# A graph and feed-forward layer on one core: three edits to its last stage

### Which function is being tuned?

```python
x = x + relu(gat(layernorm(x)) + gnn_bias)      # attention over the edges, self loops included
xq, xs = mx_quantize(layernorm(x))              # blocks of 32, each on a 6-bit grid with one scale
wq, ws = mx_quantize(weight)                    # weight is 1024 x 1024
x = x + (xq * xs) @ (wq * ws).T + ffn_bias
```

### What does the change do?

In the last stage, for tiles from the fourth on (t >= EARLY = 3), the own row is scaled by ScalarE with another factor and added to `acc` in one VectorE operation of 1024 columns (`add_own`) where the kernel before had four of 256 columns; the ratio of each head and the Relu move to four ScalarE operations (`mix`), and `x` is then added by a plain sum. The two bias matmuls of a tile go; ScalarE writes the scaled bias into the PSUM tile (`set_bias`) before the 48 matmuls add to it, and four matmuls at the start of the stage open the PSUM buffers. The orders of VectorE, ScalarE and TensorE change: TensorE multiplies tiles 0 and 1 directly after it has transposed each, and from tile 2 on keeps the old order. The two loads of a tile share a semaphore, and a store of `acc` waits until the store before it has landed.

```diff
@@ -1708,8 +1708,9 @@
 
     x, ffn_bias, out, d_own = (g[k] for k in ("x", "ffn_bias", "out", "d_own"))
     ident, self_num, wdT, acc, zsum, tables = (g[k] for k in ("ident", "self_num", "wdT", "acc", "zsum", "tables"))
-    xp_inverse, wd_scale, wd_inverse = g["xp_inverse"], g["wd_scale"], g["wd_inverse"]
+    xp_scale, xp_inverse, wd_scale, wd_inverse = g["xp_scale"], g["xp_inverse"], g["wd_scale"], g["wd_inverse"]
     LAST = TILES - 1
+    EARLY = 3
     XN = 3
     ctx = ExitStack()
     with ctx:
@@ -1726,8 +1727,9 @@
         xr = [sb(f"xr{j}", [P, D]) for j in range(2)]
         own_row = [sb(f"own_row{j}", [P, D]) for j in range(2)]
         lin = [sb(f"lin{j}", [P, D]) for j in range(2)]
-        bias3 = sb("bias3", [3, D], BF16)
-        ones3 = sb("ones3", [3, P], BF16)
+        bias_row = sb("bias_row", [P, D])
+        bias_scale = sb("bias_scale", [P, 1])
+        self_k = sb("self_k", [P, TILES, HEADS])
         stats = sb("fstats", [P, 2, 6])
         mv = [sb(f"fmv{j}", [P, 2]) for j in range(2)]
         std = [sb(f"fstd{j}", [P, 1]) for j in range(2)]
@@ -1739,9 +1741,11 @@
         tr_ps = [ps(f"ftr_ps{j}", [P, D]) for j in range(2)]
         mm_ps = [ps(f"fmm_ps{j}", [P, D]) for j in range(2)]
 
-        bias3_in = sem("bias3_in")
-        x_in = [sem(f"fx_in{j}") for j in range(2)]
-        own_in = [sem(f"own_in{j}") for j in range(2)]
+        bias_in = sem("bias3_in")
+        rows_in = [sem(f"rows_in{j}") for j in range(2)]
+        own_added = sem("own_added")
+        mix_done = sem("mix_done")
+        bias_set = sem("bias_set")
         ratios_ready = sem("ratios_ready")
         own_scaled = sem("own_scaled")
         x1_ready = sem("x1_ready")
@@ -1758,32 +1762,36 @@
         low_ready = sem("flow_ready")
         mm_done = sem("fmm_done")
         lin_ready = sem("lin_ready")
-        x1_out = [sem(f"x1_out{j}") for j in range(2)]
+        x1_out = sem("x1_out")
         stored = [sem(f"stored{j}") for j in range(2)]
         dve_own = sem("dve_own4")
         block = ctx.enter_context(nc.Block())
         spans = lambda t: ((0, P),) if t < LAST else ((0, LAST_EVEN), (LAST_EVEN, LAST_ROWS))
 
+        def arrived(t):
+
+            return 16 * (2 * (t // 2) + 1 + len(spans(t)))
+
         @block.sync
         def _(sp):
             def load(t):
 
                 if t >= 2:
                     sp.wait_ge(x1_ready, t - 1)
-                sp.dma_start(own_row[t % 2][:, :], d_own[t * P:(t + 1) * P, :]).then_inc(own_in[t % 2], 16)
+                sp.dma_start(own_row[t % 2][:, :], d_own[t * P:(t + 1) * P, :]).then_inc(rows_in[t % 2], 16)
                 for a, b in spans(t):
-                    sp.dma_start(xr[t % 2][a:b, :], x[t * P + a:t * P + b, :]).then_inc(x_in[t % 2], 16)
+                    sp.dma_start(xr[t % 2][a:b, :], x[t * P + a:t * P + b, :]).then_inc(rows_in[t % 2], 16)
 
             def store(t):
                 sp.wait_ge(x1_ready, t + 1)
-                if t >= 2:
-                    sp.wait_ge(x1_out[t % 2], 16 * (t // 2))
+                if t >= 1:
+                    sp.wait_ge(x1_out, 16 * t)
                 for a, b in spans(t):
-                    sp.dma_start(out[t * P + a:t * P + b, :], acc[a:b, t, :]).then_inc(x1_out[t % 2], 16)
+                    sp.dma_start(out[t * P + a:t * P + b, :], acc[a:b, t, :]).then_inc(x1_out, 16)
 
             for t in range(2):
                 load(t)
-            sp.dma_start(bias3[:, :], g["d_bias"][1:2, :, :].rearrange("o a n -> (o a) n")).then_inc(bias3_in, 16)
+            sp.dma_start(bias_row[:, :], ffn_bias.unsqueeze(0).to_broadcast([P, D])).then_inc(bias_in, 16)
             load(2)
             store(0)
             for t in range(3, TILES):
@@ -1808,7 +1816,7 @@
 
             def add(t):
 
-                pool.wait_ge(x1_out[t % 2], 16 * (t // 2 + len(spans(t))))
+                pool.wait_ge(x1_out, 16 * (t + len(spans(t))))
                 pool.wait_ge(lin_ready, t + 1)
                 for a, b in spans(t):
                     nc.gpsimd.dma_start(out[t * P + a:t * P + b, :], lin[t % 2][a:b, :],
@@ -1838,8 +1846,8 @@
             own.link(nc.vector.reciprocal(inv_z[:, :, :], z32[:, :, :]))
             nc.vector.tensor_scalar(acc_w[:, :, :], inv_z[:, :, :], xp_inverse[:, :], 1.0 / NUM_SCALE, ALU.mult, ALU.mult)
             nc.vector.tensor_scalar(out_scale[:, :], wd_inverse[:, :], 1.0 / ROW_SCALE, None, ALU.mult)
-            own.link(nc.vector.memset(ones3[:, :], ROW_SCALE))
-            own.link(nc.vector.tensor_scalar(ones3[:, :], ones3[:, :], wd_scale[0:3, :], None, ALU.mult))
+            nc.vector.tensor_scalar(bias_scale[:, :], wd_scale[:, :], ROW_SCALE, None, ALU.mult)
+            nc.vector.tensor_scalar(self_k[:, :, :], self_num[:, :, :], xp_scale[:, :], NUM_SCALE, ALU.mult, ALU.mult)
             own.link(nc.vector.tensor_tensor(out=self_w[:, :, :], in0=self_num[:, :, :], in1=inv_z[:, :, :], op=ALU.mult))
             dve.sem_inc(ratios_ready, 1)
 
@@ -1852,10 +1860,20 @@
                         in1=own_row[t % 2][:, cols], op0=ALU.mult, op1=ALU.add)
                 return last
 
+            def add_own(t):
+                dve.wait_ge(own_scaled, t + 1)
+                nc.vector.tensor_tensor(out=acc[:, t, :], in0=acc[:, t, :], in1=own_row[t % 2][:, :],
+                                        op=ALU.add).then_inc(own_added, 1)
+
             def x1(t):
-                dve.wait_ge(x_in[t % 2], 16 * (t // 2 + len(spans(t))))
-                nc.vector.scalar_tensor_tensor(out=acc[:, t, :], in0=acc[:, t, :], scalar=0.0, in1=xr[t % 2][:, :], op0=ALU.max,
-                                               op1=ALU.add).then_inc(x1_ready, 1)
+                dve.wait_ge(rows_in[t % 2], arrived(t))
+                if t < EARLY:
+                    nc.vector.scalar_tensor_tensor(out=acc[:, t, :], in0=acc[:, t, :], scalar=0.0, in1=xr[t % 2][:, :], op0=ALU.max,
+                                                   op1=ALU.add).then_inc(x1_ready, 1)
+                else:
+                    dve.wait_ge(mix_done, t - EARLY + 1)
+                    nc.vector.tensor_tensor(out=acc[:, t, :], in0=acc[:, t, :], in1=xr[t % 2][:, :],
+                                            op=ALU.add).then_inc(x1_ready, 1)
 
             def moments(t):
                 dve.wait_ge(x1_ready, t + 1)
@@ -1953,17 +1971,31 @@
             scales_and_mix(1, 2)
             x1(2)
             moments(2)
+            low(0)
+            add_own(3)
             root(2)
-            for t in range(1, TILES + 2):
-                if 0 <= t - 2 < TILES:
+            grid(1, None)
+            scales(2)
+            x1(3)
+            moments(3)
+            add_own(4)
+            root(3)
+            low(1)
+            scales(3)
+            x1(4)
+            moments(4)
+            add_own(5)
+            grid(2, 4)
+            for t in range(3, TILES + 2):
+                if t >= 4:
                     low(t - 2)
-                if t + 2 < TILES:
-                    scales_and_mix(t + 1, t + 2)
-                    x1(t + 2)
-                elif t + 1 < TILES:
+                if t + 1 < TILES:
                     scales(t + 1)
                 if t + 2 < TILES:
+                    x1(t + 2)
                     moments(t + 2)
+                if t + 3 < TILES:
+                    add_own(t + 3)
                 if t < TILES:
                     grid(t, t + 2 if t + 2 < TILES else None)
 
@@ -1972,11 +2004,29 @@
             act.wait_ge(ratios_ready, 1)
 
             def scale_own(t):
-                act.wait_ge(own_in[t % 2], 16 * (t // 2 + 1))
+                act.wait_ge(rows_in[t % 2], arrived(t))
+                weight = self_w if t < EARLY else self_k
                 for h in range(HEADS):
                     cols = slice(h * C, (h + 1) * C)
-                    last = nc.scalar.activation(own_row[t % 2][:, cols], own_row[t % 2][:, cols], ACT.Copy, scale=self_w[:, t, h:h + 1])
+                    last = nc.scalar.activation(own_row[t % 2][:, cols], own_row[t % 2][:, cols], ACT.Copy, scale=weight[:, t, h:h + 1])
                 last.then_inc(own_scaled, 1)
+
+            def mix(t):
+
+                act.wait_ge(own_added, t - EARLY + 1)
+                for h in range(HEADS):
+                    cols = slice(h * C, (h + 1) * C)
+                    last = nc.scalar.activation(acc[:, t, cols], acc[:, t, cols], ACT.Relu, scale=acc_w[:, t, h:h + 1])
+                last.then_inc(mix_done, 1)
+
+            def set_bias(t):
+
+                if t == 0:
+                    act.wait_ge(bias_in, 16)
+                    act.wait_ge(mm_done, 1)
+                if t >= 2:
+                    act.wait_ge(lin_ready, t - 1)
+                nc.scalar.activation(mm_ps[t % 2][:, :], bias_row[:, :], ACT.Copy, scale=bias_scale[:, :]).then_inc(bias_set, 1)
 
             def deviation(t):
                 act.wait_ge(var_ready, t + 1)
@@ -1995,32 +2045,48 @@
                 act.wait_ge(tr_done, t + 1)
 
```

(53 more changed lines are left out.)

### What did one profiled run look like?

One profiled execution on the slowest core, in us unless ns is written; L12 is line 12 of the kernel. 1 busy time (PEld: TensorE's weight loads), 2 busy tenths in 40 slices (PEclk: granted clock), 3 DMA queues, 4 the chain that ended last, 5 costly groups with the idle time before them and its releaser, 6 DMA issues. The chain is left out here.

```text
span 1554.4 us, 36733 instructions
## 1 busy us (share of the span) xinstructions
PE 1385.1 (89%) x10949; PEld 961.7 (62%) x10949; DVE 1254.6 (81%) x2681; ACT 855.3 (55%) x2181; POOL 697.7 (45%) x630
## 2 busy tenths in 40 slices
PE   7997878888999867899999999999997099999997
PEld 5785444554444356788888888888886044444443
DVE  7887788888984276787888788878886899999990
ACT  3665111111234377788888888888885334434421
POOL 1002601000136078776767667667664244444441
PEclk9998999999999989999999999999999589999999
DMA  6775644442345278889998989999997547677643
GB/s 224 263 274 145 247 175 141 141 141 90 122 169 185 102 252 274 322 311 331 318 340 315 335 312 344 320 328 323 332 330 253 179 136 168 175 182 180 155 73 46
DMA packets 111652, 351.84 MB, mean 226 GB/s; under 512 B 24594, under 2 KB 24866, under 8 KB 111324
## 3 DMA queue, kind: packets, MB, share of 16 engines
q0 software_dynamic: 69504, 223.72, 43.9%
q1 hardware_dynamic: 38716, 126.30, 23.8%
q10 hardware_dynamic: 3360, 0.91, 0.3%
HBM read 307.14 MB, written 68.88 MB: 242 GB/s over the span
## 5 line engine op out<-in xcount | busy, mean ns | idle before, releaser
L1684 PE MATMUL sum_ps<-xg,wgt 128*128 128x256 f16 x5280 | 600.5, 273 | 56.7 <-ACT wgt L1656 27.8
L1656 ACT ACTIVATE wgt<-hot,tables 128x128 f16<-128x128 f16 x1760 | 543.9, 389 | 104.8 <-DVE hot L1595 66.0
L1684 PEld LDWEIGHTS sum_ps<-xg,wgt 128*128 128x128 f16 x5280 | 500.8, 98 | 120.0 <-ACT wgt L1656 44.5
L1571 POOL DMA_INDIRECT xg<-d_xp,tables x432 | 429.4, 994 | 183.7 <-issue 140.9
L1466 PE MATMUL xp_ps<-w,xh 128*128 128x512 f16 x1200 | 284.6, 388 | 15.3 <-DMA gbias<-d_bias 8.5
L1637 DVE TENSOR_TENSOR acc<-sum_ps,acc 128x1024 f32 x220 | 269.5, 1225 | 0.0
L2053 PE MATMUL fmm_ps<-wdT,tables 128*128 128x512 f16 x1200 | 265.3, 382 | 0.0
L2053 PEld LDWEIGHTS fmm_ps<-wdT,tables 128*128 128x128 f16 x1200 | 115.9, 98 | 148.2 <-issue 13.7
L1466 PEld LDWEIGHTS xp_ps<-w,xh 128*128 128x128 f16 x1200 | 113.9, 100 | 144.5 <-issue 22.6
L1396 ACT ACTIVATE xp<-xp_ps,half_scale 128x1024 f16<-128x1024 f32 x25 | 27.8, 1113 | 295.8 <-PE xp_ps L1480 295.8
L1603 DVE TENSOR_TENSOR wgt<-hot,tables 128x512 f16<-128x512 f16 x440 | 169.1, 431 | 0.1
(11 more groups left out here) (300 smaller groups left out, 1522.3 us busy)
## 6 DMA issues: line engine op xcount, KB each, us to landing
d_xnT<-xnT SPq DMA_DIRECT2D x25, 512.0 KB, 2.9
tables<-d_lo SPq DMA_DIRECT2D x40, 320.0 KB, 3.7
d_xp<-xp SPq DMA_DIRECT2D x25, 512.0 KB, 2.6
d_own<-xp_own SPq DMA_DIRECT2D x25, 512.0 KB, 4.0
own_row<-d_own SPq DMA_DIRECT2D x25, 512.0 KB, 4.4
wdT<-in_x_dram SPq DMA_DIRECT2D x24, 512.0 KB, 4.2
xnT<-d_xnT SPq DMA_DIRECT2D x24, 512.0 KB, 5.1
xr<-in_x_dram SPq DMA_DIRECT2D x24, 512.0 KB, 5.4
```

The costliest lines, as they stand in the source:

```text
L1571: nc.gpsimd.indirect_dma_start(out=xg[s][u][:, :, :].rearrange("p a n -> p (a n)"), out_offset=None, in_=d_xp, in_offset=bass.IndirectOffs ...
L1656: last = nc.scalar.activation(wgt[j % WB][u][:, h, :], hot[j % TURN][u][:, :], ACT.Copy, scale=col(numT[:, h, :], u, k))
L1684: last = nc.tensor.matmul(sum_ps[s][:, h * C:(h + 1) * C], w[u][:, a * HEADS + h, :], x[u][:, b, h * C:(h + 1) * C], start=(u == 0 and h % ...
```

### How fast was the old version?

| | |
|---|---|
| time, median of 3 runs | 1555.01 us (1553.99 to 1558.13) |
| profiled execution, its own time | 1556.24 us |
| its span | 1554.4 us |
| last stage | from about 1199.6 us to the end |
| busy in 1400 to 1500 us | PE 100.00, DVE 97.06, ACT 41.05, POOL 46.25 us |
| busy in 1210 to 1220 us | PE 0.00, DVE 9.64, ACT 1.44, POOL 2.75 us |
| granted PE clock, 1210 to 1250 us / from 1260 us to 1540 us | 0.50 / 1.00 |

### What was predicted before the run?

The prediction took TensorE and VectorE, with ScalarE becoming a link, to bound the last stage: 1 us gained over some 18 tiles, 4 us lost at the opening, some 3.5 us back at the end; 1555 us, range 1547 to 1562.

### Did it help?

About level: a run takes 0.39% more time than it did.

The changed kernel takes 1562.27 us (median of 18 runs, 1558.36 to 1565.18), the kernel before in the same sessions 1556.81 us (18 runs). The ratio is 1.0039, with a 95% interval of 1.0029 to 1.0048: slower by 0.4%, where no change was forecast as the likeliest case. The time is 7.3 us above the forecast 1555 us and just past the end of its range, 1562 us.

A forecast was written before the change was run, and what follows sets the result against it.

The forecast's parts named there:

- The balance between TensorE and VectorE: Last stage: both engines take 12.06 us a tile; TensorE loses 0.53 us of bias matmuls, VectorE stays near 11.9 us.
- TensorE tile of 11.34 us: Last stage: TensorE's time a tile without bias matmuls, worth 13 us over 25 tiles if nothing else held it.
- fast rival: Last stage: VectorE and ScalarE keep up, so TensorE's shorter tile gives 1543 us; faster had chance 0.26.
- The loop through ScalarE: Middle tiles: product end through ScalarE, addition and GpSimd to products, 24.0 us for two tiles; some 18 tiles give 1 us.
- The end: Last three tiles of the last stage, without own rows: some 3.5 us back.
- The opening: Start of the last stage: products of tile 0 about 15 us sooner, but VectorE's third grid 4 us later.
- The strongest way to the slow side: Last stage: ScalarE loop some 0.3 us longer than summed through handoffs, 18 tiles giving 1561 us; slower had chance 0.22.

### Why was the prediction wrong?

**The main cause.** The kernel became 0.39% slower (1562.27 against 1556.81 us) because of its new opening order, in which the first two tiles are multiplied as soon as they are transposed. With only that order put back the changed kernel took 1558.86 us (ratio to before 1.0014, and 5.6 us less from the stage's first load to its last matmul); with only that order put into the kernel before it took 1561.15 us (ratio 1.0029, stage 3.7 us longer). The early products need VectorE and ScalarE to write their halves ahead of the work of tile 2, and what the stage waits for are these two, not TensorE: tile 0 gained 14.7 us, and tile 2 lost 5.2. In the kernel before, by its trace, TensorE's late start cost nothing: its tiles followed each other 11.87 us apart, faster than VectorE's 12.07, and by 1391 us it had caught up.

**The balance between TensorE and VectorE** was read rightly in the main. The prediction said that TensorE, busy without a gap, was held by VectorE at 12.06 us a tile and that the 0.53 us of bias matmuls would bring little. Before, the stretch from the multiply-back of tile 5 to that of tile 21 takes 193.1 us, in the changed kernel 193.9: not 1 us less, as summed, but 0.7 more. The prediction's TensorE tile of 11.34 us is 11.87 less 0.53; beside the 12.06 us that it names, 25 tiles would make 18 us and not 13, which bears only on its fast rival.

**The loop through ScalarE** was right as a mechanism and nearly in size. From the end of one product over output scaling, bias write, high half, own row, addition, rounding and multiply-back to the end of the product two tiles on, the prediction summed 24.0 us; pairs of tiles measured 24.23. That this costs was shown by moving the bias write behind the own row: 11.86 us a tile, and 1556.88 us in all (ratio 1.0005). That one move brings back about as much as the old opening order does, 5.0 us of the stage. So the gain of one VectorE addition in place of four parts is real, 12.07 to 11.86 us a tile where the prediction had 11.9 for VectorE, and the order on ScalarE takes it away again. The estimate of the addition, 1.16 us from a similar sum, measured 1.23.

**The end** was right: the prediction had 3.5 us back from the last tiles, and the time from the multiply-back of tile 21 to the last matmul fell from 60.9 to 57.5 us.

**The opening** is the step that failed. The prediction put the third grid 4 us later and took that as the opening's whole price. Counted from the stage's first load, the third multiply-back came 7.6 us later, and the sixth 9.4; with 0.7 us more in the middle and 3.4 less at the end that is the stage's 6.7 us. Four things were missing.

- A wait of VectorE for ScalarE. The low half of tile 1 needs its high half, which stands behind the normalising of tile 3 and the mixing of tile 4, and its transposes, which stand behind a multiply-back that GpSimd has behind its next division: VectorE stood 3.87 us, for which the sum had nothing. With the high half and that multiply-back moved ahead the wait was 0.93 us and the kernel took 1558.81 us (ratio 1.0023), its stage 2.7 us shorter.
- The clock. Before, TensorE's slow stretch ended with the products of tile 0, and from the transposes of tile 1 on it was never idle. In the changed kernel it is done with tile 1 early and then waits 10.89 us for tile 3; the granted clock falls to 0.50, which is 1.2 of 2.4 GHz, and the transposes (1.97 us, not 1.09) and products (12.60, not 10.5) of the next round are slow. With matmuls filling the wait the clock stayed at 1.00 and the kernel took 1560.27 us (ratio 1.0020), its stage 3.2 us shorter. The Trainium skill, in "TensorE: Matmul & The Clock Gate", Part 1, under "What's actually happening", says that a clock gate passes fewer pulses to the array according to how busy it has been recently; this trace agrees, with 0.50 after the wait and 1.00 with matmuls in its place.
- The way from late products to the next tiles. The prediction used its loop only for the middle. At the opening, ScalarE's output scaling of tile 2 waits for products that end 7.2 us later than before, and all behind it waits too: the interval before the sixth multiply-back is 14.57 us. With the clock kept up it was 12.25.
- The price of the other edits at the start. With the old order put back, the sixth multiply-back is still 3.8 us later than before. Part of it is there at the first multiply-back: it comes 23.8 to 25.2 us after the first load in the six kernels that begin alike, 22.4 before. Two reasons stand in the trace and were not tried alone: with one semaphore for both loads of a tile, the first own row is scaled 4.8 us and not 3.3 us after the stage's first load, and the table load ahead of the first square root starts 2.0 us later, behind that and the first bias write.

The wait (2.7) and the clock (3.2) add up to about the 5.6 us of the opening order, but the two were not taken away together, and tile by tile the fit is worse: the old order brings 4.4 us by tile 2, where the shorter wait brings 2.4, and 1.2 us more from there to tile 5, where the clock brings 2.9. How the order's price divides is therefore known only roughly. Against the kernel before 1.1 us remain with the old order: 3.8 lost at the start, 0.6 and 2.1 won later.

The strongest way to the slow side was named as a ScalarE loop 0.3 us longer, ending at 1561 us. The time came close to that, for another reason: the loop was 0.1 us a tile longer than summed. That agreement is luck.

The mixing's price on ScalarE needed no measuring. The Trainium skill, in "ScalarE: Activation LUTs", under "What ACT_TABLE_LOAD costs", gives 186 ns and 93 ns for a scale read from memory beside 0.833 ns a column, which for 256 columns is an estimate of 492 ns; the trace has 497.

### What carries over to other kernels?

A tile started early is only worth what the pacing engine can spare for it: where VectorE and ScalarE set the period, feeding TensorE sooner delays the tiles behind and opens an idle gap, and TensorE comes out of the gap at half clock (here 10.89 us idle, then 3.2 us lost). When work moves between engines, write down the loop with every instruction that stands in order between a buffer's release and the next tile, and do it for the first tiles as well as for the middle. An instruction with a wide window belongs behind those that the next engine waits for: the bias write had, by the timeline, some 11 us between the release of its buffer and the products that need it, and its place cost 5 us.

### What did the runs show of the hardware that was not expected?

One slow round of TensorE, 3 us in all, reached the end of the kernel almost undiminished, although TensorE stands idle 5% of the middle stretch (170.17 us busy of 180 from 1310 to 1490): 44 matmuls that nobody reads made the kernel faster.

And GpSimd and VectorE seem to hold each other up. The changed kernel, and then the kernel before with the new opening alone, which has no addition of 1024 columns at this place:

```profile
1244.28 1.21 DVE L1865 TENSOR_TENSOR acc<-acc,own_row 128x1024 f32<-128x1024 f32 x1
1244.34 2.92 POOL L1814 TENSOR_TENSOR tables<-tables,fscale 128x1024 f32<-128x1024 f32 x1
...
1246.10 1.18 DVE L146 TENSOR_TENSOR frstd<-frstd,fnewton 128x1 f32<-128x1 f32 x1
```

```profile
1240.45 1.91 POOL L1806 TENSOR_TENSOR tables<-tables,fscale 128x1024 f32<-128x1024 f32 x1
...
1241.44 0.93 DVE L146 TENSOR_TENSOR frstd<-frstd,fnewton 128x1 f32<-128x1 f32 x1
```

GpSimd's multiply-back of tile 1 takes 1.0 us longer (2.92 us, not 1.91) where it starts 0.06 us behind VectorE's addition, and VectorE's operation on one column (1.18 and 0.93 us, not 0.16) ends both times within 0.02 us of GpSimd's. The same pair stands in the runs with the filled wait and with the later bias write. The traces fit each engine waiting for the other's instruction to end; no run was made to show it. By the timeline the 1.0 us lies on the way to the high half of tile 1, and so in the opening's loss.
